# Two-layer graph attention on one core: key tiles added on VectorE ahead of the denominators' products, weighted scores held twice, five heads on GpSimd, and new orders

### What does this kernel compute?

```python
# layer 0: one head, additive logits, leaky ReLU, softmax over keys
feat_proj = feats @ W_fc + b_fc
q, k = feat_proj @ w_q + b_q, feat_proj @ w_k + b_k
masked = leaky(q + swapaxes(k) + (1 - adj) * -1e9)
x = softmax(masked) @ feat_proj + feats
# layer 1: 8 heads of 32 features, scores weighted by (adj + 1e-9)
Q, K, V = (x @ W + b, split in 8 heads)
scores = Q K^T / sqrt(32) + (a[:, None] + c[None, :] + b_g) + log(adj + 1e-9)
out = softmax(scores) @ V + x
```

### What does the change do?

- `add_tiles` on VectorE adds the two key tiles of two weighted heads into `sums`, four times a graph; `denominators` multiplies `sums` by the ones once where it ran over two key tiles.
- `pT` is a pair, one for even and one for odd graphs.
- GpSimd weights head 5 too; VectorE weights 1, 3 and 7.
- `add_bfc` is gone: `add_x` adds b_fc and `x_in` itself, in two instructions of one feature tile each. `x_in` has three buffers. `add_bv` moves from GpSimd to ScalarE.
- `masked`, `leaky`, `p0` and `p0n` share the pair `att0`, and `lnD` shares `recD`; each is overwritten in place.
- One of the two memsets of the stacks moves to VectorE. The first x and adj are loaded ahead of the biases.
- All five engines have a new order within a step, and some parts run one step earlier. `node_values` comes ahead of `keys` and `queries`.

```diff
-POOL_HEADS = (0, 2, 4, 6)
+POOL_HEADS = (0, 2, 4, 5, 6)
-        x_in = pair("x_in", [P, FT, NODES])
+        x_in = [sb(f"x_in{i}", [P, FT, NODES]) for i in range(3)]
-        pT = sb("pT", [P, HEADS, NT, NODES])
+        pT = pair("pT", [P, HEADS, NT, NODES])
+        sums = sb("sums", [P, HEADS, NODES])
...
             def exp(k, h):
                 if h in POOL_HEADS:
-                    dst = pT[:, h, :, :]
-                    if k >= 1:
-                        act.wait_ge(d_ps, count(k - 1, GROUPS, h // 4 + 1))
-                        act.wait_ge(av_ps, count(k - 1, GROUPS, h // 4 + 1))
+                    dst = pT[k % 2][:, h, :, :]
+                    if k >= 2:
+                        act.wait_ge(summed_sb, count(k - 2, HEADS // 2, 2 * (h // 4) + 2))
+                        act.wait_ge(av_ps, count(k - 2, GROUPS, h // 4 + 1))
...
             def add_x(k):
                 dve.wait_ge(x1_ps, count(k + 1))
-                dve.wait_ge(xb_sb, count(k + 1))
...
-                nc.vector.tensor_tensor(x1T[k % 2][:, :, :], halves(X[:, :]), xb[k % 2][:, :, :], ALU.add).then_inc(x1T_sb, 1)
+                for c in range(FT):
+                    op = nc.vector.scalar_tensor_tensor(x1T[k % 2][:, c, :], halves(X[:, :])[:, c, :], bfc_col[:, c:c + 1], x_in[k % 3][:, c, :],
+                                                        ALU.add, ALU.add)
+                op.then_inc(x1T_sb, 1)
...
+            def add_tiles(k, n):
+
+                wait_weighted(dve, k, 2 * n + 1)
                 if k >= 1:
+                    dve.wait_ge(d_ps, count(k - 1, GROUPS, n // 2 + 1))
+                h = slice(2 * n, 2 * n + 2)
+                nc.vector.tensor_tensor(sums[:, h, :], pT[k % 2][:, h, 0, :], pT[k % 2][:, h, 1, :], ALU.add).then_inc(summed_sb, 1)
...
-            def denominators(k, g, j):
+            def denominators(k, g):
+
+                pe.wait_ge(summed_sb, count(k, HEADS // 2, 2 * g + 2))
...
                 for r in range(4):
-                    op = pe.matmul(halves(D[:, :])[HD * r:HD * r + HD, g, :], ones[:, :], pT[:, 4 * g + r, j, :],
-                                   start=(j == 0), stop=(j == NT - 1), tile_position=(0, HD * r))
+                    op = pe.matmul(halves(D[:, :])[HD * r:HD * r + HD, g, :], ones[:, :], sums[:, 4 * g + r, :],
+                                   start=True, stop=True, tile_position=(0, HD * r))
...
-DEPTH = 7
+DEPTH = 8
```

More of the change, by code:

```diff
@@ L110, in build @@
         s_scaled, s_whi, s_wlo, s_cols = sem("weights_scaled"), sem("weights_hi_ready"), sem("weights_lo_ready"), sem("bias_columns_ready")
-        x_loaded = [sem(f"x_loaded{i}") for i in range(2)]
+        x_loaded = [sem(f"x_loaded{i}") for i in range(3)]
         adj_loaded = [sem(f"adj_loaded{i}") for i in range(2)]
@@ L142, in count, with dma_count @@
             return k * per + more
-        def dma_count(k, dmas=1):
-            return 16 * dmas * (k // 2 + 1)
+        def dma_count(k, dmas=1, buffers=2):
+            return 16 * dmas * (k // buffers + 1)
         def pool_weighted(h):
@@ L180, in load_all, with rows, load_x, load_adj @@
                         sp.dma_start(dst, src).then_inc(done, 16)
-            def load_weights0():
+            def rows(a, k):
+                return a[k:k + 1, :, :].rearrange("b (t p) n -> p (b t) n", p=P)
+            def load_x(k):
+                if k >= 3:
+                    sp.wait_ge(xhi_sb, count(k - 2))
+                    sp.wait_ge(xlo_sb, count(k - 2))
+                    sp.wait_ge(x1T_sb, count(k - 2))
+                sp.dma_start(x_in[k % 3][:, :, :], rows(xT, k)).then_inc(x_loaded[k % 3], 16)
+            def load_adj(k):
+                if k >= 2:
+                    sp.wait_ge(penalty_sb, count(k - 1))
+                sp.dma_start(adj_nat[k % 2][:, :, :], rows(adj, k)).then_inc(adj_loaded[k % 2], 16)
+            def load_adjT(k):
+                if k >= 2:
+                    sp.wait_ge(wT_sb, count(k - 1))
+                sp.dma_start(adj_tr[k % 2][:, :, :], rows(adjT, k)).then_inc(adjT_loaded[k % 2], 16)
+            def load_first():
                 weights0 = [
@@ L189, in load_weights0 @@
                 load_all(weights0, s_w)
+                load_x(0)
+                load_adj(0)
                 load_all(biases0, s_b)
@@ L259, in step @@
                 if k == 0:
-                    load_weights0()
-                if k == 1:
+                    load_first()
                     load_weights1()
-                if has(k):
[L264 to L276, removed]
+                if has(k) and k > 0:
+                    load_x(k)
+                if has(k - 7):
+                    store(k - 7)
+                if has(k - 3):
+                    load_adjT(k - 3)
+                if has(k):
+                    if k > 0:
+                        load_adj(k)
                 if has(k - 3):
                     stack(k - 3, 0)
-                if has(k - 6):
-                    store(k - 6)
+                    stack_c(k - 3)
+                    stack(k - 3, 1)
+                    stack(k - 3, 2)
+                if has(k - 4):
+                    stack_shift(k - 4)
+                if has(k - 3):
+                    stack(k - 3, 3)
             over_graphs(step)
@@ L292, in _ @@
             nc.gpsimd.memset(ac_bias[:, 1:2], 0.0).then_inc(s_const, 1)
-            for n, s in enumerate(stacks):
-                pool.wait_ge(s_const, 2 + n)
-                nc.gpsimd.memset(s[STACK:P, :, :, :, :].bitcast(F32), 1.0).then_inc(s_const, 1)
+            pool.wait_ge(s_const, 2)
+            nc.gpsimd.memset(stacks[0][STACK:P, :, :, :, :].bitcast(F32), 1.0).then_inc(s_const, 1)
             pool.wait_ge(s_const, CONSTANTS)
@@ L303, in x_low @@
                 pool.wait_ge(xhi_sb, count(k + 1))
-                nc.gpsimd.tensor_tensor(x_lo[k % 2][:, :, :], x_in[k % 2][:, :, :], x_hi[k % 2][:, :, :].bitcast(F32),
+                nc.gpsimd.tensor_tensor(x_lo[k % 2][:, :, :], x_in[k % 3][:, :, :], x_hi[k % 2][:, :, :].bitcast(F32),
                                         ALU.subtract).then_inc(xlo_sb, 1)
[L307 to L315, removed]
             def penalize(k):
@@ L341, in x1_low @@
                                         ALU.subtract).then_inc(x1lo_sb, 1)
[L343 to L352, removed]
             def split_c(k):
@@ L392, in step @@
                     prepare()
[L393 to L399, removed]
+                if has(k - 3):
+                    split_c(k - 3)
                 if has(k - 6):
                     add_x1(k - 6)
-                if has(k - 4):
-                    add_bv(k - 4)
                 if has(k - 5):
                     weigh(k - 5, 0)
+                if has(k):
+                    x_low(k)
+                if has(k - 5):
                     weigh(k - 5, 2)
-                if has(k - 3):
-                    split_c(k - 3)
-                if has(k - 5):
                     weigh(k - 5, 4)
-                if has(k - 2):
-                    x1_low(k - 2)
-                if has(k - 5):
+                    weigh(k - 5, 5)
                     weigh(k - 5, 6)
@@ L417, in step @@
                 if has(k):
-                    x_low(k)
+                    penalize(k)
+                if has(k - 2):
+                    x1_low(k - 2)
+                if has(k - 1):
+                    normalize(k - 1)
+                if has(k - 4):
+                    add_eps(k - 4)
             over_graphs(step)
@@ L442, in x_high @@
             def x_high(k):
-                act.wait_ge(x_loaded[k % 2], dma_count(k))
+                act.wait_ge(x_loaded[k % 3], dma_count(k, buffers=3))
                 if k >= 2:
                     act.wait_ge(fp_ps, count(k - 1))
-                nc.scalar.copy(x_hi[k % 2][:, :, :], x_in[k % 2][:, :, :]).then_inc(xhi_sb, 1)
+                nc.scalar.copy(x_hi[k % 2][:, :, :], x_in[k % 3][:, :, :]).then_inc(xhi_sb, 1)
             def fp_high(k):
@@ L487, in x1_high, with add_bv @@
                 nc.scalar.copy(x1_hi[k % 2][:, :, :], x1T[k % 2][:, :, :]).then_inc(x1hi_sb, 1)
+            def add_bv(k):
+                act.wait_ge(x1T_sb, count(k + 1))
+                if k == 0:
+                    act.wait_ge(s_b1, 16 * LOADS[3])
+                if k >= 2:
+                    act.wait_ge(yout_sb, count(k - 1))
+                for c in range(FT):
+                    op = nc.scalar.activation(x1b[k % 2][:, c, :], x1T[k % 2][:, c, :], ACT.Identity, bias=bv_col[:, c:c + 1])
+                op.then_inc(x1b_sb, 1)
             def high(k, made, bank, bias_col, part, done):
@@ L546, in step @@
                     prepare0()
-                if k == 2:
+                if k == 1:
                     prepare1()
[L549 to L555, removed]
                 if has(k - 3):
                     k_high(k - 3)
-                if has(k - 6):
-                    log_d(k - 6)
-                    reciprocal_d(k - 6)
-                if has(k - 2):
```

(218 more changed lines are left out.)

121 lines of the change are left out of this document (40 added, 81 removed).

### What does the profiler show before the change?

The page is one execution under the profiler, slowest core; times in us unless marked ns, Lnnn a source line. Parts: engine busy times, 40 slices in busy tenths (PEclk is TensorE's granted clock), DMA queues, the critical chain, the costliest instruction groups (busy, mean ns, idle before and its releaser), DMA issues.

```text
span 587.6 us, 15734 instructions
## 1 busy us (share of the span) xinstructions
PE 537.0 (91%) x5312; PEld 450.7 (77%) x5312; DVE 427.0 (73%) x912; ACT 406.4 (69%) x904; POOL 460.6 (78%) x683
## 2 busy tenths in 40 slices
PE   1288899999999999999999999999999999999774
PEld 1176888888888888878888888888888888886442
DVE  1236778887888888878888878878887887886542
ACT  1445767778767877777777778777777777775333
POOL 8235788888889888888888898888887899866445
PEclk9999999999999999999999999999999999999879
DMA  6126657656656666756666665676666666546601
GB/s 170 51 56 173 152 133 183 163 153 171 165 152 166 173 156 166 182 144 171 169 165 161 168 166 151 173 179 171 154 155 165 161 172 155 133 125 147 148 19 36
DMA packets 70335, 87.42 MB, mean 149 GB/s; under 512 B 10480, under 2 KB 45680, under 8 KB 70256
## 3 DMA queue, kind: packets, MB, share of 16 engines
q1 hardware_dynamic: 70256, 86.42, 57.8%
HBM read 26.62 MB, written 8.39 MB: 60 GB/s over the span
## 4 chain that ended last, share of the span: by engine, by line
PE 78%; SPq 6%; POOL 4%; issue 4%; DVE 3%; DMA 3%; ACT 2%; POOLq 0%; DVEq 0%; ACTq 0%
PE F L763 27%; PE S L860 11%; PE T L892 10%; PE O L916 8%; PE D L903 8%; PE X L763 8%; SPq L231 5%; PE X L797 3%; DMA stacks<-shift_rows 2%; DVE top L685 1%; POOL stacks L295 1%; PE X L787 1%; PE X L847 1%; PE X L872 1%; POOL pT L383 1%
## 5 line engine op out<-in xcount | busy, mean ns | idle before, releaser
L685 DVE TENSOR_REDUCE top<-S 128x2 f32<-128x512 f32 x256 | 177.1, 692 | 60.2 <-PE S L860 54.4
L383 POOL TENSOR_TENSOR pT<-pT,wT 128x512 f32<-128x512 f32 x128 | 164.3, 1293 | 7.5 <-ACT pT L531 4.2
L860 PE MATMUL S<-stacks 98*128 98x256 f32 x512 | 113.1, 302 | 3.1 <-DVE top L685 2.8
L531 ACT ACTIVATE T<-T 128x512 f32<-128x512 f32 x128 | 75.1, 587 | 46.3 <-PE T L892 46.2
L892 PE MATMUL T<-stacks 100*128 100x256 f32 x512 | 96.3, 290 | 8.2 <-DMA stacks<-shift_rows 4.0
L531 ACT ACTIVATE pT<-T 128x512 f32<-128x512 f32 x128 | 76.1, 595 | 38.6 <-PE T L892 38.5
L693 DVE TENSOR_TENSOR pT<-T,wT 128x512 f32<-128x512 f32 x128 | 87.9, 687 | 8.8 <-ACT T L531 5.3
L860 PEld LDWEIGHTS S<-stacks 98*128 98x128 f32 x512 | 78.8, 191 | 19.8 <-issue 15.2
L892 PEld LDWEIGHTS T<-stacks 100*128 100x128 f32 x512 | 74.2, 189 | 12.2 <-DVE pT L693 5.6
L903 PE MATMUL D<-pT,ones 128*32 128x256 f32 x1024 | 71.0, 396 | 0.9 <-DVE pT L693 0.9
L916 PE MATMUL O<-pT,V 128*32 128x256 f32 x1024 | 68.9, 387 | 0.0
(11 more groups left out here) (98 smaller groups left out, 1510.7 us busy)
## 6 DMA issues: line engine op xcount, KB each, us to landing
stacks<-parts SPq DMA_DIRECT2D x384, 128.0 KB, 2.4
x_in<-in_x SPq DMA_DIRECT2D x32, 256.0 KB, 3.2
adj_nat<-in_adj SPq DMA_DIRECT2D x32, 256.0 KB, 2.9
adj_tr<-in_adj_T SPq DMA_DIRECT2D x32, 256.0 KB, 3.0
out<-y_out SPq DMA_DIRECT2D x32, 256.0 KB, 2.8
stacks<-c_rows SPq DMA_DIRECT2D x32, 16.0 KB
stacks<-shift_rows SPq DMA_DIRECT2D x32, 16.0 KB
w<-in_L_gnn_W_fc SPq DMA_DIRECT2D x1, 256.0 KB, 2.8
```

The lines of the kernel that those rows point to most:

```text
L383: nc.gpsimd.tensor_tensor(pT[:, h, :, :], pT[:, h, :, :], wT[k % 2][:, :, :], ALU.mult).then_inc(pooled_sb, 1)
L531: nc.scalar.activation(dst, halves(T[h % 2][:, :]), ACT.Exp).then_inc(e_sb, 1)
L685: nc.vector.tensor_reduce(top1[k % 2][:, :, column:column + 1], halves(S[:, :]), AX.X, ALU.max).then_inc(top1_sb, 1)
L860: op = pe.matmul(halves(S[:, :])[:, t, :], stacks[k % 2][0:SHIFT_ROW, 0, r, g, P * t:P * t + P], stacks[k % 2][0:SHIFT_ROW, 1, r, g, :], s ...
```

### What were the times without the change?

| what | value |
|---|---|
| time, median of 3 runs | 590.1 us (590.0 to 591.48) |
| the profiled execution: its own time; span in the trace | 589.38 us; 587.6 us |
| granted TensorE clock, mean of the span | 0.991 of full speed |
| busy in the span: TensorE, VectorE, ScalarE, GpSimd | 537.0, 427.0, 406.4, 460.6 us |
| chain that ended last | TensorE 78%, DMA queue 6%, GpSimd 4% |
| GpSimd: one head weighted (L383), mean | 1293 ns |
| GpSimd: one half of `xb` (L314) or `x1b` (L351), mean | 482 ns |
| GpSimd: one memset of a stack's constant rows (L295), two in a row from 1.6 us | 3507 ns |

### What did the forecast say?

The prediction took TensorE to bound the kernel before and VectorE, at 15.25 us a graph plus 0.3 us of gaps, after. It summed 590 - 14 (period) - 3 (start) = 573 us, range 560 to 590 us.

### What happened to the run time?

The kernel now needs 5.4% more time.

The changed kernel takes 623.56 us (median of 4 runs, 619.64 to 625.13) against 590.79 us before: a ratio of 1.0537, 95% interval 1.0477 to 1.0598. It is slower, outside the predicted range. The profiled execution took 624.34 us, its span is 622.5 us.

The account below looks back on a forecast made before the run.

Parts of the forecast that it names:

- Half of the denominators' products go, 1.06 us a graph: On TensorE, half of the denominators' products (21.17 us for ten graphs) go, leaving about 14.95 us a graph.
- A graph costs 16.0 us: In mid-kernel before the change, 10 ScalarE reads of tile D, one a graph, in 160 us give 16.0 us a graph.
- VectorE becomes the busiest engine at 15.25 us, and the gain is capped by it: VectorE's work rises from 12.9 to 15.25 us a graph, with additions at 0.69 us each, capping the gain at 0.75 us.
- 0.3 us of gaps a graph: a period of 15.55 us: On VectorE, gaps of 0.3 us a graph give a 15.55 us period, 0.45 us less, about 14 us over 32 graphs.
- The start gains 3 us: At the kernel's start, one 3.5 us memset leaving GpSimd and the earlier loads save perhaps 3 us.
- The way to the other side that was named: VectorE, tied to TensorE by single buffers, keeps 1.2 us of waits: period 16.45 us, about 602 us; chance of slower 0.19.

### Why was the prediction wrong?

The forecast was 573 us; the kernel took 623.56 us against 590.79 before. The main cause is that the five engines, in their new orders and with work moved between them, wait for one another in rings (chains of waits that come back to their start one step later). A lap of such a ring took over 17 us, where TensorE had needed 16.2 us a graph; in the changed kernel GpSimd's weighting of head 6 came round seven times in a row after 17.19 to 17.89 us. No engine's load sets that time. With the additions undone and head 5 back on VectorE, so that TensorE had its old products again and VectorE and GpSimd were busy for less of the time than before the change, the kernel still took 628.77 us, 1.0634 times the kernel before (1.0575 to 1.0692).

That the orders act is shown by two moves that leave every engine its instructions. Making the low part of layer 1's input (`x1_low`) ahead of the edge penalty (`penalize`) on GpSimd took 10.4 us off. Loading x one step earlier, into a fourth buffer, took 14.2 us off the kernel without additions. Both moves together took 13.9 of the 33 us off the changed kernel. The other 19 us, 4.5 of them ahead of the first output, were not traced to single causes: the doubled weighted scores, the merged addition of x and b_fc, x1b on ScalarE and the shared tiles were not taken out one by one. Of these x1b is seen in the rings, 0.79 us on ScalarE in a lap.

- **"Half of the denominators' products go, 1.06 us a graph."** Right in kind: 16 products a graph were left of 32, and their busy time fell from 2.12 to 1.23 us a graph, 0.89 us. But nothing came of it, since TensorE no longer set the period: it stood idle for 8% of the middle.
- **"A graph costs 16.0 us."** Nearly: the spacing of the outputs gives 16.20 us over the run. Counting instructions in a cut-out stretch was too coarse.
- **"VectorE becomes the busiest engine at 15.25 us, and the gain is capped by it."** It did become nearly as busy as TensorE, 92% of the middle. The additions were priced at 690 ns from subtractions of the same form at the start of the kernel; beside GpSimd they took 936 ns. Yet this was not the step that failed: undoing all four, with TensorE's products back, left the time at 623.54 us, and a form that reads one operand, at 677 ns, gave back 4.7 us.
- **"0.3 us of gaps a graph: a period of 15.55 us."** This is the step that failed. It added an allowance to the load of the fullest engine and read the new order only along VectorE. The period was 17.11 us, set by rings, and VectorE stood idle for about 1.4 us a graph. One ring runs from GpSimd's head 6 through the row shifts (`shift`), `penalize` and `x1_low` to TensorE's `node_values` and all that TensorE has ahead of head 5's next scores, back to GpSimd: 17.27 us in a lap that was followed. With `x1_low` first and x early it closed without `x1_low`, from the row shifts over TensorE and ScalarE back to head 5, in 16.64 us. Another was followed in the kernel without additions. It runs from VectorE's low part of the queries (`q_low`) through twelve stack copies on SyncE and the x load behind them, 5.33 us to landing, to ScalarE, which splits x (`x_high`), and back to VectorE: 18.88 us in a lap. ScalarE waited 11.8 us for x there in the middle 320 us, but 2.0 us in the changed kernel, where the first ring leads. Before the change x was issued 13 us ahead of its use (at 302.17 us, read at 315.2); after it, 3.2 us ahead (at 314.10, read at 317.28).
- **"The start gains 3 us."** It lost 6.8 us to the first output (`divide`). TensorE's granted clock was 0.70 from 20 to 40 us and 0.74 from 40 to 60, where the kernel before held 1.00. From 20 to 30 us it stood at 0.50, its lower level (1.2 GHz), after 10 us in which TensorE was busy for 4.1 us; the kernel before, busy for 3.6 us in those 10 us, kept 1.00. Why it fell was not tried. With the clock at 1.00 and 0.83 in the two stretches, the kernel with x loaded early and `x1_low` first still began 4.5 us late, so the clock isn't all of it.
- **The way to the other side that was named**, VectorE tied to TensorE with 1.2 us of waits a graph, gave 602 us. Its sign was right, and VectorE's idle time of about 1.4 us a graph came near it, but VectorE's load was not what held the period: with additions that read one operand VectorE had about 1 us less to do a graph, TensorE's products unchanged, and the period fell by 0.07 us.

What stays open: with `x1_low` first, x early and the additions reading one operand the kernel took 611.35 us, still 1.0324 times the kernel before (1.0253 to 1.0395). TensorE waits there for the stack copies, 12.1 us in 320. Whether a chain through these copies holds the rest wasn't tried, nor were head 5 and x1b moved back in that kernel.

### What carries over to other kernels?

When a change reorders several in-order engines, the load of the fullest one is only a floor: walk each new order across the engines, from a tile's maker to its reader and on until the walk returns to its start one step later, and add up the lap. In this kernel one instruction moved in GpSimd's order was worth 10.4 us, while all four additions together, taken out for TensorE's old products, were worth nothing. Ask of work moved to another engine (here head 5 and x1b) whether it lands in a ring. Look also at loads and copies that share one issuing queue: ask how long before its reader each is issued, and behind what.

### What did the runs show of the hardware?

A VectorE addition with two SBUF operands and a GpSimd multiplication lengthen each other: 673 to 1767 ns for the addition, mean 936, and 1430 ns for GpSimd's head against 1293. Even a two-column addition (`top0q`), in its new place, went from 155 to 555 ns. A VectorE maximum over as many elements with one SBUF operand took 668 to 687 ns and left GpSimd at 1293. The Trainium skill, page "SBUF — State Buffer", section "Who interferes with whom", says that a VectorE instruction with two SBUF inputs contends with a GpSimd instruction that reads SBUF, and that a reduction never does on this chip; these runs agree.

The x load occupied SyncE for 0.52 us and landed 5.33 us after issue in a lap of the kernel without additions, behind stack copies that took SyncE 0.60 us each. The Trainium skill, page "Perfetto Trace Analysis", section "Per-instruction lifecycle: what the profiler-reported window actually captures", says that a DMA instruction's slice leaves out the whole movement of the data; the trace agrees, and the ring is only seen when the landing is followed.
